# Audio tower on eight cores: the embedding multiplied into the q, k and v weights, padded operands, ScalarE sending the shift rows, extra bf16 matmuls, new tick tables

### Which function is being tuned?

```python
h = ((log(mel @ power(rfft(window * frames)).T + 1e-6)) @ dct.T) @ w_proj + b_proj   # 250 frames x 192
def attn(x):                                   # x = layernorm(h), 12 heads of 16
    q, k, v = x @ wq.T + bq, x @ wk.T + bk, x @ wv.T + bv
    logits = einsum('bhtd,bhsd->bhts', q, k) * 0.25     # causal mask, softmax, @ v
    return concat_heads(softmax(masked logits) @ v) @ wo.T
h = h + attn(layernorm(h))
def ffn(x):                                    # integer codes
    q = clip(round(x / 0.02), -128, 127)
    g = clip(round((q @ W1.T + b1) * M1) - 10, -128, 127)
    return ((gelu_lut[g + 128] + 120) @ W2.T) * 1e-4 + b2
out = h + ffn(layernorm(h))
```

### What does the change do?

The embedding matrix, with the mean over its 192 columns taken off, is multiplied on chip into the q/k and v weights once. The projections then read the log-mel operand scaled by 1/std, with one contraction of 96 rows (41 used, the rest zero) in place of two; the 1/std column is turned instead of the four normalised blocks. The bias of v goes through Wo into one extra contraction row of the output projection. ScalarE, not SyncE, issues the shift rows' DMA. Two 512-column bf16 matmuls on a constant tile are put ahead of each group's wait for its loaded copies (from row 1 on), and others at ticks of a list; their results are not read. VectorE and GpSimd swap some fills, ScalarE takes the copy of v, and all tick tables are new. The core of the diff:

```diff
-EMBED_TICKS = 12
-
-PE_SPECTRUM, PE_MEL, PE_EMBED = 0, 5, 12
-PE_TURN, PE_PROJECT, PE_VALUES = 27, (32, 37, 40), (44, 45)
-PE_SCORES, PE_SHIFT, PE_LOGITS, PE_MIX = 68, 92, 118, 134
-(PE_BACK, PE_TURN2, PE_OUT, PE_CODES, PE_FFN1, PE_FFN2) = (
-    (170, 172), 175, (183, 186), 207, (214, 218, 230), (241, 240))
...
-DVE_STATS, DVE_NORM, DVE_VALUES, DVE_MAXIMA = 19, 23, 47, 69
-DVE_DIVIDE, DVE_ATTN, DVE_STATS2, DVE_ROUND, DVE_CODES = (170, 171), 187, 190, 198, 207
-DVE_STEPS, DVE_STEP, DVE_RESULT = 214, 226, 242
-
-POOL_ROOT, POOL_LEFT, POOL_PART2, POOL_SPLIT = 16, (22, 40, 45), (24, 47, 56), 85
-POOL_ROOT2, POOL_BASE = 192, 199
-
-SP_STORE, SP_LOAD, SP_SHIFT, SP_RESULT = (39, 52, 61), (40, 57, 69), 100, 244
-
-PE_LOOKUP, DVE_LOOKUP, DVE_BASE, ACT_TABLES = 44, 24, 31, 109
-END = TICKS * HEADS * (ROWS - 1) + SP_RESULT + 1
...
+EMBED_AT = (0, 10, 18, 26, 37, 42, 61, 71)
+ROW_AT = (0, 48, 97, 147, 196, 246, 295, 343)
+BACK_AT = ROW_AT
+
+PE_SPECTRUM = 5
+PE_MEL = 10
+PE_EMBED = 17
+PE_QKV = 19
+PE_TURN = 21
+PE_PROJECT = (24, 30, 42)
+PE_VALUES = (44, 52)
+PE_SCORES = 66
+PE_SHIFT = 90
+PE_LOGITS = 108
+PE_MIX = 126
+PE_BACK = (163, 169)
+PE_TURN2 = 174
+PE_OUT = (178, 177)
+PE_CODES = 195
+PE_FFN1 = (202, 216, 221)
+PE_FFN2 = (233, 228)
+PE_LOOKUP = 46
...
+ACT_SHIFT = 92
+ACT_EXP = 111
...
+SP_STORE = (29, 42, 49)
+SP_LOAD = (37, 50, 75)
+SP_RESULT = 264
+
+FILL_FIRST = 13
+FILL_AT = (6, 6, 6, 6, 13, 15, 30, 44, 44, 44, 44, 46, 54, 54, 54, 54, 54, 69, 95, 95, 97, 97,
+    98, 98, 100, 103, 126, 505, 513, 517, 527, 528, 530, 530, 530, 530, 532, 533, 534, 535, 540,
+    545, 546, 553)
+END = 673
...
-    return GROUP * group - (PE_LOGITS - PE_SHIFT) // TICKS
+    row, g = divmod(group, GROUPS)
+    tick = ROW_AT[row] + TICKS * GROUP * g + PE_SHIFT
+    before = [n for n in range(ROWS * HEADS)
+              if ROW_AT[n // HEADS] + TICKS * (n % HEADS) + PE_LOGITS < tick]
+    return len(before) if before else -1
+
+
+def shifts_until(head):
+
+    return sum(shift_head(group) <= head for group in range(ROWS * GROUPS))
...
             load_frames(0)
             bring(fourier[:], "fourier", fourier_in)
+            sp.wait_ge(weights_padded, 1)
+            bring(mel_t[:, 0:MELS], "mel_t", mel_in)
             bring(embed_w[:], "embed_w", embed_in)
-            bring(mel_t[:], "mel_t", mel_in)
+            load_frames(1)
+            bring(wqk[:], "wqk", wqk_in)
+            bring(wv[:], "wv_t", wv_in)
             bring(ident[:], "identity", ident_in)
-            bring(wqk[:], "wqk", wqk_in)
+            load_frames(2)
             bring(bqk[:], "bqk", wqk_in)
-            bring(wv[:], "wv_t", wv_in)
-            sp.dma_start(bv[:], a["bv"].to_broadcast([TB, D])).then_inc(wv_in, 16)
-            load_frames(1)
+            for r in range(3, ROWS):
+                load_frames(r)
             bring(later_keys[:], "later_keys", causal_in)
             bring(later_keys_f[:], "later_keys_t", causal_in)
             bring(w2_i[:], "w2_t", ffn_in)
             bring(w1_i[:], "w1_t", ffn_in)
-            load_frames(2)
-            bring(wo[:], "wo_t", wo_in)
-            for r in range(3, ROWS):
-                load_frames(r)
+            bring(wo[0:DC], "wo_t", wo_in)
+            sp.wait_ge(bias_padded, 1)
+            sp.dma_start(bv_t[:, :, DC:DC + 1], a["bv"].rearrange("o (c p) -> p c o", p=DC),
+                         allow_slow_non_contiguous=True
+                         ).then_inc(wo_in, 16)
...
-            def keep_shift(G):
-
-                r, g = divmod(G, GROUPS)
-                sp.wait_ge(shift_rows_ready, G + 1)
-                if r >= 2:
-                    sp.wait_ge(logits_done, HEADS * (r - 2) + GROUP * (g + 1))
-                sp.dma_start(queries[r % 2][KQ_ROWS:SHIFT_ROWS, g * GROUP:(g + 1) * GROUP, :],
-                             shift_rows[G % 2][:].rearrange("p q n -> p (q n)")
-                             ).then_inc(shift_in[G % 2], 16)
...
+                pe.wait_ge(centred_ready, 3)
+                for c in range(2):
+                    last = mm(back_ps[0:DC, 1, c * (MELS + 1):(c + 1) * (MELS + 1)],
+                              embed_c[:, c * DC:(c + 1) * DC], embed_w[:, 0:MELS + 1],
+                              start=True, stop=True)
+                last.then_inc(turned_setup, 1)
+
+            def mel_qkv_setup():
+
+                pe.wait_ge(wqk_in, 32)
+                pe.wait_ge(wv_in, 16)
+                pe.wait_ge(mel_out_ready, 1)
+                pe.wait_ge(mel_turned_ready, 1)
+                for c in range(2):
+                    mm(back_ps[0:MELS + 1, 0, 0:GROUPS * 128], mel_turned[:, c, :],
+                       wqk[:, c, :, :].rearrange("p g n -> p (g n)"),
+                       start=(c == 0), stop=(c == 1))
+                for c in range(2):
+                    last = mm(back_ps[0:MELS + 1, 1, 0:D], mel_turned[:, c, :], wv[:, c, :],
+                              start=(c == 0), stop=(c == 1))
+                last.then_inc(mel_qkv_done, 1)
...
+                pe.wait_ge(wo_in, 32)
+                for c in range(2):
+                    last = mm(back_ps[0:DC + 1, 1, D:2 * D], bv_t[:, c, :], wo[0:DC, c, :],
+                              start=(c == 0), stop=(c == 1))
...
-                mm(logits_ps[0:MELS, 1, 0:NT], mel_t[:], power[r % 2][:],
+                mm(logits_ps[0:KP, 1, 0:NT], mel_t[:], power[r % 2][:],
                    start=True, stop=True).then_inc(mel_done, 1)
...
-            def x1_turn(r):
+            def rstd1_turn(r):
                 if r == 0:
                     pe.wait_ge(ident_in, 16)
                 else:
                     pe.wait_ge(val_ready, r)
-                pe.wait_ge(x1_ready, r + 1)
-                for c in range(2):
-                    for b in range(BLOCKS):
-                        o = c * NT + b * TB
-                        last = nc.tensor.transpose(front_ps[0:DC, o:o + TB],
-                                                   x1[:, b, c * DC:(c + 1) * DC], ident[0:TB, 0:TB])
-                last.then_inc(x1_turned, 1)
+                pe.wait_ge(rstd1_ready, 2 * r + 2)
+                for b in range(BLOCKS):
+                    last = nc.tensor.transpose(front_ps[0:KP, b * TB:(b + 1) * TB],
+                                               rstd1[:, b:b + 1].to_broadcast([TB, KP]),
+                                               ident[0:TB, 0:TB])
+                last.then_inc(rstd1_turned, 1)
             def project(r, g):
                 if r == 0 and g == 0:
-                    pe.wait_ge(wqk_in, 32)
+                    pe.wait_ge(mel_qkv_ready, 1)
                 if g == 0:
-                    pe.wait_ge(x1_t_ready, r + 1)
+                    pe.wait_ge(x1_mel_ready, r + 1)
                 else:
                     pe.wait_ge(whole_ready, r * GROUPS + g)
-                for c in range(2):
-                    last = mm(front_ps[:, 0:NT], wqk[:, c, g, :], x1_t[:, c, :],
-                              start=(c == 0), stop=(c == 1))
-                last.then_inc(project_done, 1)
+                mm(front_ps[:, 0:NT], mel_qk[:, g, :], x1_mel[:],
+                   start=True, stop=True).then_inc(project_done, 1)
             def values(r, b):
-                if r == 0:
-                    pe.wait_ge(wv_in, 32)
                 pe.wait_ge(whole_ready, (r + 1) * GROUPS)
-                for c in range(2):
-                    last = mm(front_ps[0:TB, b * D:(b + 1) * D], x1_t[:, c, b * TB:(b + 1) * TB],
-                              wv[:, c, :], start=(c == 0), stop=(c == 1))
-                last.then_inc(values_done, 1)
+                mm(front_ps[0:TB, b * D:(b + 1) * D], x1_mel[:, b * TB:(b + 1) * TB], mel_v[:],
+                   start=True, stop=True).then_inc(values_done, 1)
...
-                if h % GROUP == 0:
-                    pe.wait_ge(copies_in[p][h // GROUP], GROUP_LOADS * (r // 2 + 1))
                 if n >= 2:
                     pe.wait_ge(max_ready, n - 1)
+                if h % GROUP == 0:
+                    if r:
+                        for _ in range(2):
+                            mm(score_ps[:, n % 2, :], busy[:, 0:128], busy[:], start=True, stop=True)
+                    pe.wait_ge(copies_in[p][h // GROUP], GROUP_LOADS * (r // 2 + 1))
                 mm(bank[:, TB:TRI], q_rows[:, TB:NT], k_rows, start=True, stop=True)
                 mm(bank[:, 0:TB], q_rows[:, 0:TB], k_rows[:, 0:TB], start=True, stop=True
...
-                turned = logits_ps[0:PARTS * GROUP, m % 2, :].bitcast(BF16)
+                turned = logits_ps[0:KP, m % 2, :].bitcast(BF16)
                 for b in range(BLOCKS):
                     o = SHIFT_AT + b * (TB + 1)
                     last = nc.tensor.transpose(
                         turned[:, o:o + TB],
-                        shift_parts[:, b].rearrange("p j h -> p (j h)"), ident_b[0:TB, 0:TB])
+                        shift_parts[:, b, :], ident_b[0:TB, 0:TB])
                 last.then_inc(shift_turned, 1)
...
```

(198 more changed lines are left out.)

103 lines of the change are left out of this document (36 added, 67 removed).

### What does the profiler show before the change?

How to read it: one execution, slowest core, us unless ns; L and a number is a source line. 1 busy time by engine, 2 the same in 40 slices (tenths; PEclk the granted TensorE clock), 3 DMA queues, 4 the chain that set the end, 5 groups by cost and what they waited for, 6 DMA issues and landing times.

```text
span 258.6 us, 4909 instructions; the slowest of 8 cores (247.0 to 258.6 us)
## 1 busy us (share of the span) xinstructions
PE 210.1 (81%) x1550; PEld 155.0 (60%) x1550; DVE 136.0 (53%) x607; ACT 115.7 (45%) x282; POOL 80.7 (31%) x212
## 2 busy tenths in 40 slices
PE   3429999968798798899899989988985998878450
PEld 1205575636576576678678678766854786747240
DVE  0024626384237519838946974983795175352510
ACT  2112436643355545466476556546644244642020
POOL 9210321432324136245415426523531041020300
PEclk9999999995579979999999999999999569996555
DMA  5771144344444544434344554453445200010001
GB/s 108 184 171 40 30 120 114 89 116 108 100 109 120 124 120 109 122 101 103 96 116 112 144 128 113 98 133 78 116 132 122 60 26 8 1 32 0 30 3 35
DMA packets 38794, 23.72 MB, mean 92 GB/s; under 512 B 28668, under 2 KB 38446, under 8 KB 38766
## 3 DMA queue, kind: packets, MB, share of 16 engines
q1 hardware_dynamic: 38204, 23.18, 36.3%
q10 hardware_dynamic: 562, 0.20, 0.3%
HBM read 12.47 MB, written 10.75 MB: 90 GB/s over the span
## 4 chain that ended last, share of the span: by engine, by line
SPq 32%; DMA 29%; PE 18%; DVE 10%; issue 5%; ACT 2%; POOL 2%; POOLq 0%; ACTq 0%
DMA parts_kept<-parts 22%; SPq L409 20%; SPq L419 7%; DMA frames<-in_frames 4%; PE back_ps L669 4%; SPq L429 3%; DVE score_ps L1154 2%; PE back_ps L699 2%; SPq L370 2%; DMA queries<-shift_rows 2%; PE back_ps L709 2%; DVE x L1197 2%; PE mix_ps L513 1%; PE front_ps L540 1%; PE mix_ps L631 1%
## 5 line engine op out<-in xcount | busy, mean ns | idle before, releaser
L1154 DVE CUSTOM_DVE_ANT_0 score_ps<-score_ps,later_keys 125x125 f32<-125x125 f32 x192 | 63.0, 375 | 49.4 <-PE score_ps L566 49.2
L867 ACT ACTIVATE probs<-logits_ps 125x375 f32<-125x375 f32 x96 | 44.9, 479 | 33.6 <-PE logits_ps L606 33.6
L972 POOL TENSOR_TENSOR left<-whole,parts 128x250 f32<-128x250 f32 x24 | 15.8, 659 | 67.4 <-ACT parts L838 67.4
L565 PE MATMUL score_ps<-keys,queries 96*125 96x250 bf16 x96 | 28.9, 301 | 6.2 <-DMA keys<-parts_kept 4.3
L602 PE MATMUL logits_ps<-later_keys_t,ident_b 125*125 125x250 bf16 x96 | 28.7, 299 | 6.0 <-DMA queries<-shift_rows 4.7
L540 PE MATMUL front_ps<-x_t,wqk 96*128 96x250 f32 x96 | 31.4, 458 | 2.1 <-ACT whole L835 2.1
L604 PE MATMUL logits_ps<-queries,keys 99*125 99x250 bf16 x96 | 27.4, 286 | 0.0
L1154 DVE DVE_READ_ACCUMULATOR2_ANT peak<- 125x1 f32 x192 | 26.8, 140 | 0.0
L540 PEld LDWEIGHTS front_ps<-x_t,wqk 96*128 96x128 f32 x96 | 20.1, 229 | 8.5 <-ACT whole L835 4.9
L565 PEld LDWEIGHTS score_ps<-keys,queries 96*125 96x125 bf16 x96 | 13.7, 143 | 15.3 <-DVE peak L1154 6.1
L566 PE MATMUL score_ps<-keys,queries 96*125 96x125 bf16 x96 | 21.8, 227 | 0.0
(11 more groups left out here) (110 smaller groups left out, 370.3 us busy)
## 6 DMA issues: line engine op xcount, KB each, us to landing
parts_kept<-parts SPq DMA_DIRECT2D x96, 62.5 KB, 2.8
queries<-parts_kept SPq DMA_DIRECT2D x24, 187.5 KB, 2.8
keys<-parts_kept SPq DMA_DIRECT2D x24, 187.5 KB, 3.2
parts_kept<-parts SPq DMA_DIRECT2D x24, 125.0 KB, 2.3
out<-result SPq DMA_DIRECT2D x8, 187.5 KB
w_i<-in_w_t SPq DMA_DIRECT2D x2, 576.0 KB, 10.4
frames<-in_frames SPq DMA_DIRECT2D x8, 97.7 KB
queries<-shift_rows SPq DMA_DIRECT2D x24, 5.9 KB
```

What stands on the lines that cost most here:

```text
L565: mm(bank[:, TB:TRI], q_rows[:, TB:NT], k_rows, start=True, stop=True)
L867: nc.scalar.activation(probs[G % 2][:, j, :], logits_ps[0:TB, m % 2, 0:TRI], ACT.Exp, scale=HD ** -0.5).then_inc(exp_done, 1)
L1154: last = v.tensor_tensor_reduce(bank[:, keys_of], bank[:, keys_of], later_keys[:, NT - width:NT], 1.0, 2 * MASKED, ALU.add, ALU.max, peak[ ...
```

### How fast was the old version?

| what | before |
|---|---|
| median of 3 runs (lowest, highest) | 260.04 us (257.21, 261.67) |
| profiled execution, its own time | 260.44 us |
| its span, slowest core (all cores) | 258.6 us (247.0 to 258.6) |
| mean granted clock, slowest core | 0.894 |
| TensorE busy | 210.1 us (81%) |
| TensorE weight load busy | 155.0 us (60%) |
| VectorE busy | 136.0 us (53%) |
| ScalarE busy | 115.7 us (45%) |
| GpSimd busy | 80.7 us (31%) |
| SyncE queue waiting for stores (L419), 100 to 150 us | 13.1 us in 7 waits |

### What was expected?

The prediction took the full SyncE queue and the busy TensorE to bound the rows together. From 260 us it took 19 for rows and 5 for the clock, and added 2 for set-up and lead-in: 238 us, range 226 to 251.

### Did it help?

New time over old: 0.8925, so faster.

The changed kernel takes 232.69 us (median of 10 runs, 230.7 to 235.74) against 260.08 us before (10 runs, 257.21 to 262.69): a ratio of 0.8925 (0.8872 to 0.8978). Its profiled execution took 231.49 us, the span of its slowest core is 229.6 us, and the cores lie between 224.6 and 229.6 us, where before they lay between 247.0 and 258.6.

The account below looks back on a forecast made before the run.

Parts of the forecast that it names:

- the largest term: Rows of twelve heads: about 18.3 us each, 2.4 less, worth 19 us over eight rows.
- The row's time: Row of twelve heads, read between 100 and 150 us: about 20.7 us before, about 18.3 after, 2.4 less.
- The SyncE queue is full, so 2.3 us of issue a row less is 2.3 us won.: SyncE queue in the rows: taken as full; three shift rows at 0.76 us leave it, 2.3 us a row.
- Two stores ahead of the second load hide waits.: SyncE queue in each row: should hide one or two of the second load's three waits, 1 to 3 us more.
- TensorE's lighter work, 2.2 us a row: TensorE in the rows: half the projections gone, 2.0 us a row, and two of four transposes, about 0.25.
- both engines shared the blame: Rows between 100 and 150 us: SyncE queue full and TensorE busy 46.36 of 50 us, both blamed for the pace.
- The extra matmuls: TensorE: six a row, 2 to 3 us a row if nothing hid them; part falls into idle time before a wait.
- the strongest rival: Rows and tail: extra matmuls fully on TensorE's path, ScalarE stalls, tail clock stays low; about 266 us; slower by over 2%: 0.04.
- The clock, 5 us: 65 to 80 and 200 to 215 us: clock kept up by padding and extra matmuls, 2 to 4 us each, 5 counted.
- Set-up and lead-in, 2 us more: Before the first projection: longer set-up and some lead-in lost in the new tables, about 2 us more.

### Why the prediction came out right, and which of its steps did not

The forecast was 238 us (226 to 251), faster; measured were 232.69 against 260.08, a ratio of 0.8925. The total came out near, but in part by luck: the mechanism given for the largest term was wrong, and the time was won in other stretches than the one from which it was worked out.

**The main cause.** The gain is one of parts that work only together: the shift rows moved from SyncE to ScalarE, the new tick tables, and the new work on TensorE (the multiplied weights with the shorter way to the projections, and the extra matmuls). Leaving out the first, with all else changed, brought the kernel to 261.29 us, ratio 0.9845 (0.9622 to 1.0067): nearly the whole gain was gone. Leaving out the last, with the new tables and the shift rows moved but the old projections, no padding and no extra matmuls, gave 0.982 (0.9708 to 0.9931). In the old tables, the shift rows moved to ScalarE alone gave 0.997, half of the projections and value products left out gave 1.01 (0.9879 to 1.0321), and both together 1.0187 (1.0039 to 1.0335); the full change without the tables alone was not run. The full change, measured again on another chip, gave 0.9001 (0.8867 to 0.9136).

Where the time was won is seen from the heads started (their second score product), as means over the eight cores of each profiled execution:

| kernel | heads before 100 us | heads in 100 to 150 us |
|---|---|---|
| before | 34.3 | 28.5 |
| changed | 40.1 | 30.1 |
| changed, second measurement | 39.8 | 29.1 |
| changed, no extra matmuls | 39.0 | 29.0 |
| changed, projections and value products issued twice | 37.8 | 26.6 |
| changed, shift rows on SyncE | 35.6 | 25.0 |
| before, with the new tables and the shift rows moved | 31.9 | 27.4 |

Most of the lead is there at 100 us. In the last of these kernels it is missing altogether: on its slowest core TensorE ran at 0.59 of its clock between 30 and 80 us, busy 46.03 of 50 us, and held 64% of the chain that ended last, with the projections as the largest line. In the changed kernel, with the extra matmuls out or with the products issued twice, 38 to 39 heads are started by 100 us all the same; with the extra matmuls gone and the old number of products, 32. So either the lighter products or the extra matmuls seem nearly to do, which fits that taking out one of them costs only 1 or 2 points of the ratio. But the last kernel also lacks the shorter way to the projections (two transposes fewer, no normalised blocks), the padding and the moved copies, so it is not shown that its lead is lost by TensorE's work alone.

That the kernel before had two limits of almost the same height, the SyncE queue (13.1 of 50 us spent waiting for its own stores) and TensorE (busy 46.36 of the same 50 us), is a possible reading and not shown: lowering both in the old tables gave 1.0187, at a mean clock of 0.868 in place of 0.913.

**The row's time.** The forecast took 20.7 us a row from 29 heads between 100 and 150 us, and 2.4 less after. From first to last head the slowest cores give 21.7 and 19.2 us a row, 2.5 less, and the means of the cores 1.9 less. The size is near, but by luck: in the stretch that was read, the slowest cores start 29 heads both before and after, and the means rise only from 28.5 to 30.1 (29.1 in the second measurement), a gain of 0.4 to 1.1 us a row. The rest was won before 100 us and behind 150 us, and the slowest core gained more than the others.

**"The SyncE queue is full, so 2.3 us of issue a row less is 2.3 us won."** This step failed. A queue that is never idle need not be short of issue time: it waited for its own stores, and that wait has a length of its own. In the kernel before, with the 24 issues moved to ScalarE, it waited 58.5 us for its stores in place of 43.1 (40 to 200 us) and the time stayed. In the changed kernel, 24 spare issues more on SyncE cost about 1 us (235.78 against 234.81). What costs is the waiting in one line: with the shift rows on SyncE in the new tables TensorE waited 12.6 us for them between 100 and 200 us, while SyncE spent 22.3 us (40 to 200 us) waiting for the next row's parts and 12.9 us waiting for shift rows that were not ready, with its stores standing behind. That these waits are the direct cause of TensorE's is read from the order of the ticks (a store at tick 91 of a row, the shift rows at 96); no run moved them singly. The clock fell too, to between 0.83 and 0.93 in the two halves of 100 to 200 us on the eight cores, where the changed kernel has 1.00, and its share of the loss was not taken apart.

**"Two stores ahead of the second load hide waits."** Waits for stores went from 13.1 to 7.5 us in 100 to 150 us, while 14.0 us of waits for input show slack where there was none. Between 40 and 200 us they went from 43.1 to 19.5 us, but to 36.2 in the second profile of the same kernel, so the direction is right and the size open; no run changed the order of stores and loads alone.

**TensorE's lighter work, 2.2 us a row.** Its size in busy time was right: the products issued twice added 15.8 us, 2.0 a row. In the kernel's time it was not: half the products left out of the kernel before gave nothing (1.01), and in the changed kernel the products issued twice cost 5 to 7 us by the ratio (0.918) and 6 to 12 us of the time between first and last head. The forecast said that both engines shared the blame and added their two terms; the gains do not add.

**The extra matmuls.** The forecast counted about 55 of them; the trace has 90, with 29.0 us of busy time, because more stand at ticks of the list. Taking all of them out made the kernel not faster but, if anything, slower: 242.53 us, ratio 0.9075 (0.8732 to 0.9419), which does not tell it from the changed kernel. So the strongest rival, that they lie on TensorE's path in full while ScalarE stalls, about 266 us, did not come.

**The clock, 5 us.** Its size was not measured as a whole, and it did not come where it was expected. In 65 to 80 us it rose only from 0.69 to 0.81. Without the extra matmuls 30 to 80 us is at 0.69 in place of 0.90, the mean over cores and executions 0.90 in place of 0.95, and yet nearly as many heads are started by 100 us. Behind the last head the mean clock was 0.73 and now is 0.89 on the slowest cores, and that part takes 40.4 us in place of 44.8; without the extra matmuls it takes 3.0 us more (43.2 against 40.2, means of the cores), out of 3.8 won there by the means. With half the products left out of the kernel before, the mean clock fell from 0.913 to 0.872, and a stretch behind one of 16.95 us busy in 20 was granted 0.66, a mixture of the levels 1.2 and 2.4 GHz: this edit lowered the clock, which may be a part of why it did not pay. The Trainium skill, TensorE: Matmul & The Clock Gate, section "What's actually happening", says that "the default state is throttled, and activity releases the throttle"; the lower clock with less work (0.872 against 0.913), and the higher one with matmuls whose results nobody reads (0.90 against 0.69 in 30 to 80 us), agree.

**Set-up and lead-in, 2 us more.** Wrong in sign. The first head starts 4.4 us earlier on the slowest cores (37.5 against 41.9 us), 6.7 by the means, though the weights are multiplied first and 13 extra matmuls lead. By the means it is 35.8 us in the changed kernel, 34.6 without the extra matmuls, and 40.8 with the new tables and moved shift rows alone, so most of the lead comes with the rest of the change, the extra matmuls apart.

**What stays open.** Between the tables with the moved shift rows (0.982) and the full change (0.8925 and 0.9001) lie the multiplied weights with two transposes fewer and a shorter chain to the projections, the padding to 96 rows, the copies and fills that changed engines, and the extra matmuls. Taking the extra matmuls out cost about 1 point of the ratio and issuing the products twice about 2; the rest was not divided, and neither the padding nor the extra matmuls in the old kernel were tried by themselves.

### What carries over to other kernels?

When a DMA-issuing queue is never idle, look whether it issues or waits: if it waits, fewer issues may buy nothing (here 24 fewer gave 0.997), but a transfer that others wait for should not stand behind an entry that waits for something else. Parts that measured as nothing alone or in a pair (0.997, 1.01, 1.0187) belong here to a gain of a tenth; so take parts out of the full set as well as putting them in one by one. On TensorE, work removed should be judged with the granted clock of the stretch behind it, on every core. And a rate read from one stretch should be held against the same stretch afterwards: here it did not change, and the time was won elsewhere.

### What did the runs show of the hardware?

Leaving out half of the fp32 projections and value products lowered the mean granted clock of the kernel before from 0.913 to 0.872, and the kernel with less TensorE work took 1.01 times as long (0.9879 to 1.0321); doubling them in the changed kernel left the clock at 0.95. In one execution of it a core that kept 1.00 from 100 to 180 us took 243.2 us and one that had 0.66 in a part of it 268.5; executions of the kernel before lie as far apart in places (242.7 to 266.3 us), so the spread itself is not put down to the edit. In the old kernel with the new tables, a core with a recorded clock of 1.00 between 30 and 80 us ran its projections in 630 ns each, where one at 0.59 took 658: the record of a core's clock should be held against the durations of its matmuls. Ninety bf16 matmuls of 512 columns, 29.0 us busy, brought the mean clock from 0.90 to 0.95 and did not lengthen the kernel. A DMA issue of 5.9 KB held ScalarE's queue 0.73 us (median of 24) and in the kernel before SyncE's 0.79 us (median of 24, 0.70 to 0.88); moving 24 of them to ScalarE did not lengthen the kernel (0.997).
